# Second block of each expert two pieces behind the first, own tiles' router path first, output projection begun beside the last pieces

**Profiler page.** The page is one execution under the profiler, slowest core; times in us unless marked ns, Lnnn a source line. Parts: engine busy times, 40 slices in busy tenths (PEclk is TensorE's granted clock), DMA queues, the critical chain, the costliest instruction groups (busy, mean ns, idle before and its releaser), DMA issues.

```text
span 2681.8 us, 39780 instructions; the slowest of 8 cores (2602.0 to 2681.8 us)
## 1 busy us (share of the span) xinstructions
PE 2146.1 (80%) x12867; PEld 1206.5 (45%) x12867; DVE 953.7 (36%) x2025; ACT 974.2 (36%) x1930; POOL 577.9 (22%) x677
## 2 busy tenths in 40 slices
PE   1238889988998889888988899888988798976744
PEld 1225446444554446444644465445644464442311
DVE  4723342424233422333143324242334224421436
ACT  3313443434334443434243434443344324441000
POOL 0041222222222122212222222222222222221000
PEclk9759999999999999999998999999989999988877
DMA  8732999998999899999999999999898989999687
GB/s 276 148 71 49 179 177 175 161 182 160 177 168 178 164 178 171 172 174 169 165 179 176 157 172 173 182 170 179 165 175 168 184 149 179 180 177 306 175 253 217
DMA packets 112965, 470.10 MB, mean 175 GB/s; under 512 B 52848, under 2 KB 57200, under 8 KB 83056
## 3 DMA queue, kind: packets, MB, share of 16 engines
q0 software_dynamic: 95248, 386.26, 81.0%
q1 hardware_dynamic: 16240, 80.06, 8.6%
q10 hardware_dynamic: 1280, 1.25, 0.1%
HBM read 1373.41 MB, written 84.08 MB: 543 GB/s over the span
## 4 chain that ended last, share of the span: by engine, by line
PE 58%; DMA 26%; issue 6%; DVE 5%; ACT 3%; DVEq 1%; ACTq 1%; POOL 1%; another core or an unknown queue 0%; SPq 0%; POOLq 0%
DMA ring<-wall,widx 19%; PE PM L499 19%; PE PA L421 11%; PE PM L521 10%; PE PA L389 8%; PE PA L467 3%; DMA wring<-watt 3%; DMA xn_scr<-xn_tmp 2%; DMA attn_out<-ao_scr 2%; PE PM L478 1%; DVE resid L956 1%; PE PA L439 1%; PE PA L454 1%; PE PA L441 1%; PE PA L397 1%
## 5 line engine op out<-in xcount | busy, mean ns | idle before, releaser
L499 PE MATMUL PM<-ring,xT 128*128 128x384 bf16 x4096 | 762.9, 344 | 141.8 <-DMA ring<-wall,widx 138.8
L499 PEld LDWEIGHTS PM<-ring,xT 128*128 128x128 bf16 x4096 | 411.7, 102 | 453.8 <-issue 221.2
L521 PE MATMUL PM<-ring,hT 128*128 128x512 bf16 x1536 | 381.5, 402 | 81.8 <-DMA ring<-wall,widx 39.8
L421 PE MATMUL PA<-xnT,wring 128*128 128x512 bf16 x1536 | 347.6, 379 | 0.0
L1029 POOL DMA_INDIRECT ring<-wall,widx x192 | 197.1, 1027 | 691.1 <-PE PM L499 331.0
L619 ACT ACTIVATE sl<-gs 128x192 f32<-128x192 f32 x256 | 92.9, 363 | 674.6 <-DVE gs L921 659.1
L1024 POOL DMA_DIRECT2D ring<-wall x190 | 107.2, 564 | 810.4 <-PE PM L499 497.0
L521 PEld LDWEIGHTS PM<-ring,hT 128*128 128x128 bf16 x1536 | 152.9, 102 | 280.2 <-issue 131.4
L921 DVE TENSOR_SCALAR gs<-PM 128x192 f32<-128x192 f32 x256 | 91.3, 357 | 497.9 <-PE PM L499 489.4
L389 PE MATMUL PA<-wring,xnT 128*128 128x256 bf16 x2048 | 241.1, 276 | 28.3 <-issue 26.8
L928 DVE TENSOR_TENSOR gs<-gs,sl 128x192 f32<-128x192 f32 x256 | 91.7, 358 | 416.8 <-ACT sl L623 378.0
(11 more groups left out here) (121 smaller groups left out, 1915.8 us busy)
## 6 DMA issues: line engine op xcount, KB each, us to landing
ring<-wall POOLq DMA_DIRECT2D x190, 1536.0 KB
wring<-watt POOLq DMA_DIRECT2D x64, 512.0 KB
y4b<-y_scr SPq DMA_DIRECT2D x16, 2048.0 KB, 18.1
xstage<-x_tiles SPq DMA_DIRECT2D x16, 1024.0 KB, 16.2
resid<-x_tiles SPq DMA_DIRECT2D x1, 8192.0 KB, 31.0
out<-resid SPq DMA_DIRECT2D x16, 512.0 KB, 11.4
xn_scr<-xn_tmp SPq DMA_DIRECT2D x8, 512.0 KB, 10.9
ao_scr<-atst SPq DMA_DIRECT2D x32, 128.0 KB
```

The lines of the kernel that those rows point to most:

```text
L421: mm = tensor.matmul(out=PA[bank][:], lhsT=wring[w % NW][:, k * HD:(k + 1) * HD], rhs=xcols(k, tg * 512, 512), start=(k == 0), stop=(k == ...
L499: mm = tensor.matmul(out=PM[bank][:, 0:384], lhsT=xT[b % 2][:, k * P:(k + 1) * P], rhs=buf[:, k * 384:(k + 1) * 384], start=(k == 0), stop ...
L521: mm = tensor.matmul(out=PM[bank][:], lhsT=hT[:, j * P:(j + 1) * P], rhs=buf[:, j * 1024 + c * 512: j * 1024 + (c + 1) * 512], start=(j == ...
```

**Starting point.**

| | us |
|---|---|
| time, median of 3 runs | 2674.97 (2665.86 to 2689.62) |
| the profiled execution's own time | 2683.41 |
| its span on the slowest core (core 3) | 2681.8 |
| spans of the 8 cores | 2602.0 to 2681.8 |
| PE busy | 2146.1 (80% of the span) |
| DVE busy | 953.7 (36%) |
| ACT busy | 974.2 (36%) |
| GpSimd's DMA queue (q0) | 386.26 MB, 81.0% of 16 engines' span |
| mean granted TensorE clock, core 3 | 0.921 |

**Reference program.**

```python
xn = layernorm(x)                                    # x: (4, 2048, 2048) f32
qkv = xn @ W_qkv.T                                   # 16 heads of 128
q, k = rms_norm(rope(q)), rms_norm(rope(k))
attn = softmax(causal(q @ k.T / sqrt(128))) @ v
attn = attn @ W_o.T
w, idx = top_k(softmax(xn @ gate), 4)                # 32 experts, w divided by its sum
for e in experts:                                    # the tokens that chose e
    g, u = split(xn @ gate_up[e])                    # 2048 -> 2 * 768
    ffn += w[e] * ((u * silu(g)) @ down[e])          # 768 -> 2048
out = x + attn + ffn
```

**Modification.** The second block of an expert runs two pieces behind the first one, not one. The attention steps are spread over all but the last 22 expert steps, and the first 8 steps of the output projection stand beside the last 8 expert steps; its weights go through 11 buffers (4 of the attention's weight ring, 7 in the last ring buffers). The sums of the experts' rows run through 3 buffers (before: 4), and the output is stored from ScalarE's queue. In the prologue the staging buffers lie elsewhere (7 for the input, 4 for the normalized rows), so that three expert pieces are loaded early; stores of normalized rows move to ScalarE's queue, tables too, the evacuations of the other half's tiles go to ScalarE, and the router's selection follows tile 11, its placing tile 15.

```diff
 NW = 4
-NX = 9
+NX = 7
 FAR = 1 << 20
 LN_EPS = 1e-5
 RMS_EPS = 1.1920929e-07
...
     for e in range(NE):
         m, x = 2 * e, 2 * e + 1
         out.append(piece_step(m, 0))
         if e > 0:
-            out.append(("DN", m - 1, 1))
-        out += [("TX", x, 0), piece_step(m, 1), piece_step(x, 0), piece_step(m, 2), piece_step(x, 1),
-                piece_step(m, 3), piece_step(x, 2), ("HT", m, 0), piece_step(m, 4), piece_step(x, 3),
-                piece_step(m, 5)]
+            out += [("HT", m - 1, 0), piece_step(m - 1, 4)]
+        out.append(piece_step(m, 1))
+        if e > 0:
+            out.append(piece_step(m - 1, 5))
+        out += [("TX", x, 0), piece_step(m, 2), piece_step(x, 0), piece_step(m, 3), piece_step(x, 1),
+                ("HT", m, 0), piece_step(m, 4), piece_step(x, 2)]
         if e + 1 < NE:
             out.append(("TX", m + 2, 0))
-        out += [("HT", x, 0), piece_step(x, 4)]
-    return out + [("DN", NB - 1, 1)]
+        out += [piece_step(m, 5), piece_step(x, 3)]
+    return out + [("HT", NB - 1, 0), piece_step(NB - 1, 4), piece_step(NB - 1, 5)]
 
 
 LEAD = 16
-SPARE = 8
+SPARE = 22
 
 
 def schedule():
 
-    att, exp = attention_steps(), expert_steps()
-    slots = [i for i, st in enumerate(exp) if st[0] != "TX"][:-SPARE]
+
+    att, exp, wo = attention_steps(), expert_steps(), output_steps()
+    every = [i for i, st in enumerate(exp) if st[0] != "TX"]
+    slots, ends = every[:-SPARE], every[-NT:]
     out, pos = list(att[:LEAD]), LEAD
     for i, st in enumerate(exp):
         out.append(st)
-        if st[0] != "TX" and i <= slots[-1]:
+        if i in slots:
             upto = LEAD + -(-(slots.index(i) + 1) * (len(att) - LEAD) // len(slots))
             out += att[pos:upto]
             pos = upto
+        if i in ends:
+            out.append(wo[ends.index(i)])
     assert pos == len(att)
-    return out + output_steps()
+    return out + wo[NT:]
 
 
...
-    y4b = [at(f"y4b{i}", [P, 2 * D], F32, RING + i * 16384 if i < 3 else M0) for i in range(4)]
-    xstage = [at(f"xstage{i}", [P, D], F32, RING + i * 8192 if i < 7 else M0 + (i - 7) * 8192) for i in range(NX)]
-    xn_tmp = [at("xn_tmp0", [P, D], BF16, M0 + 16384), at("xn_tmp1", [P, D], BF16, M0 + 20480)]
+    y4b = [at(f"y4b{i}", [P, 2 * D], F32, off) for i, off in enumerate((RING, RING + 16384, M0))]
+    wend = [at(f"wend{i}", [P, 2048], BF16, RING + 32768 + i * 4096) for i in range(7)]
+    xstage = [at(f"xstage{i}", [P, D], F32, off) for i, off in enumerate(
+        (M0, M0 + 8192, AT, AT + 25600, RING + 36864, RING + 45056, RING + 53248))]
+    xn_tmp = [at(f"xn_tmp{i}", [P, D], BF16, off) for i, off in enumerate(
+        (M0 + 16384, M0 + 20480, WR + 8192, WR + 12288))]
     lnst = [at(f"lnst{i}", [P, 24], F32, C0 + i * 96) for i in range(2)]
     lnrow = [at(f"lnrow{i}", [P, 8], F32, C0 + 256 + i * 32) for i in range(4)]
...
+
+
+    def ln_evac_act(i, half):
+        return i >= NT or (half == 1 and i % 2 == 1)
 
 
     def w_piece(kind, u, v):
 
     def w_count(w):
         return 16 * (w // NW + 1)
+
+
+
+    def wo_buffer(j):
+        if j % 11 < 4:
+            return wring[j % 11], w_in[j % 11], w_count(48 + j % 11 + 4 * (j // 11))
+        return wend[j % 11 - 4], we_in[j % 11 - 4], 16 * (j // 11 + 1)
 
 
...
-        scalar.dma_start(out=identb[:], in_=constb_d[0]).then_inc(c_id, 16)
-        scalar.dma_start(out=fconst[:], in_=fconst_d[:]).then_inc(c_fc, 16)
         scalar.dma_start(out=trib[:], in_=constb_d[3]).then_inc(c_const, 16)
         scalar.dma_start(out=onesb2d[:], in_=constb_d[2]).then_inc(c_const, 16)
         scalar.dma_start(out=permb[:], in_=constb_d[1]).then_inc(c_const, 16)
         scalar.dma_start(out=maskm[:].rearrange("p (j t) -> p j t", t=P),
                          in_=mask_d[:].rearrange("j p t -> p j t")).then_inc(c_const, 16)
+        scalar.dma_start(out=rtc[:], in_=rtc_d[:]).then_inc(rt_in, 16)
+        scalar.dma_start(out=pay[:], in_=tokc_d[:]).then_inc(rt_in, 16)
+        scalar.dma_start(out=tab_d[:], in_=tab0_d[:]).then_inc(tab_pre, 16)
         scalar.wait_ge(c_fc, 16)
         for i in range(NTS + 1):
...
-                if i >= 2:
-                    bank, n = MU["LN", i - 2, 1]
+                if i >= 4:
+                    bank, n = MU["LN", i - 4, 1]
                     scalar.wait_ge(m_full[bank], n + 1)
-                    if i - 2 < NT:
-                        scalar.wait_ge(xs_st[i % 2], 16 * ((i - 2) // 2 + 1))
+                    if i - 4 < NT:
+                        scalar.wait_ge(xs_st[i % 4], 16 * ((i - 4) // 4 + 1))
                 scalar.drain()
-                scalar.activation(out=xn_tmp[i % 2][:], in_=xstage[i % NX][:], func=AF.Identity,
+                scalar.activation(out=xn_tmp[i % 4][:], in_=xstage[i % NX][:], func=AF.Identity,
                                   bias=row[:, 4:5], scale=row[:, 3:4]).then_inc(ln_out, 1)
+                if i < NT:
+                    scalar.wait_ge(ln_out, i + 1)
+                    scalar.dma_start(out=xn_d[i * P:(i + 1) * P, :], in_=xn_tmp[i % 4][:]).then_inc(xs_st[i % 4], 16)
                 if i == NTS - 2:
                     scalar.dma_start(out=rope[:, 0:TSEQ], in_=rope_d[0]).then_inc(c_rope, 16)
                     scalar.dma_start(out=rope[:, TSEQ:2 * TSEQ], in_=rope_d[1]).then_inc(c_rope, 16)
-            if i >= 1 and (i - 1) % 2:
-                bank, n = MU["LN", i - 1, 1]
-                scalar.wait_ge(m_full[bank], n + 1)
-                scalar.copy(out=x_half(1, i - 1), in_=half_in(bank)).then_inc(m_free[bank], 1)
-            if i == 12:
+            for half in range(2):
+                if i >= 1 and ln_evac_act(i - 1, half):
+                    bank, n = MU["LN", i - 1, half]
+                    scalar.wait_ge(m_full[bank], n + 1)
+                    scalar.copy(out=x_half(half, i - 1), in_=half_in(bank)).then_inc(m_free[bank], 1)
+            if i == 11:
                 scalar.wait_ge(rt_sub, 1)
                 scalar.activation(out=r_w[:], in_=r_w[:], func=AF.Exp).then_inc(rt_ex, 1)
         q = 0
                 q += 1
             elif kind == "DN":
                 act_dn(scalar, u, v)
+        for s in range(2 * NT):
+            half, tb = s // NT, s % NT
+            scalar.wait_ge(cmb_dve, s + 1)
+            a_read(scalar, "W", 2 * half, tb)
+            a_read(scalar, "W", 2 * half + 1, tb)
+            scalar.dma_start(out=out_d[tb][:, half * 1024:(half + 1) * 1024],
+                             in_=resid[:, tb * D + half * 1024:tb * D + (half + 1) * 1024]).then_inc(out_st, 16)
+        scalar.wait_ge(out_st, 16 * 2 * NT)
 
...
-            for half in range(2 - (i - 2) % 2):
-                bank, n = MU["LN", i - 2, half]
-                vector.wait_ge(m_full[bank], n + 1)
-                vector.tensor_copy(out=x_half(half, i - 2), in_=half_in(bank)).then_inc(m_free[bank], 1)
+            for half in range(2):
+                if not ln_evac_act(i - 2, half):
+                    bank, n = MU["LN", i - 2, half]
+                    vector.wait_ge(m_full[bank], n + 1)
+                    vector.tensor_copy(out=x_half(half, i - 2), in_=half_in(bank)).then_inc(m_free[bank], 1)
 
     def dve_cos(vector, h, t):
...
 
     def dve_sum(vector, s):
         half, tb = s // NT, s % NT
-        vector.wait_ge(y4_in[s % 4], 16 * (s // 4 + 1))
+        vector.wait_ge(y4_in[s % 3], 16 * (s // 3 + 1))
         cols = slice(tb * D + half * 1024, tb * D + half * 1024 + 1024)
         for j in range(4):
             vector.drain()
             add = vector.tensor_tensor(out=resid[:, cols], in0=resid[:, cols],
-                                       in1=y4b[s % 4][:, j * 1024:(j + 1) * 1024], op=ALU.add)
+                                       in1=y4b[s % 3][:, j * 1024:(j + 1) * 1024], op=ALU.add)
         add.then_inc(cmb_dve, 1)
 
     def run_vector(vector):
-        for i in range(13):
+        for i in range(12):
             dve_ln(vector, i)
         route_top4(vector)
-        dve_ln(vector, 13)
+        for i in range(12, NTS):
+            dve_ln(vector, i)
         route_places(vector)
-        for i in range(14, NTS + 2):
-            dve_ln(vector, i)
         vector.wait_ge(c_rope, 32)
-        q, late = 0, None
+        q, late, sums = 0, None, 0
         for kind, u, v in SCHED:
             if late is not None:
                 if late[0] == "GU":
                 if (u, v) == (0, 0):
                     vector.wait_ge(res_in, 16)
                 dve_w(vector, u, v)
-                if u % 2:
-                    dve_sum(vector, (u // 2) * NT + v)
+                if u > 0:
+                    upto = (u * NT + v + 1 - NT) * 2 // 3
+                    for s in range(sums, upto):
+                        dve_sum(vector, s)
+                    sums = upto
             elif kind == "TX":
                 bank, n = MU["TX", u, 0]
...
 
+    def load_wo(gpsimd, j):
+        buf, landed, count = wo_buffer(j)
```

(135 more changed lines are left out.)

**Effect.** New time over old: 0.9757, so faster.

The changed kernel took 2617.16 us (median of 4 runs, 2608.13 to 2621.64) against 2677.73 us of the kernel before in the same comparison; the ratio is 0.9757, 95% interval 0.9715 to 0.9798. That is 2.4% or 65 us faster, inside the stated range and 32 us above the stated 2585 us. In some executions of any of these kernels the cores of one die show a lower clock and the time is longer: ratios leave these out, medians include them, and gains in microseconds are worked out from the ratios with 2680 us as the kernel before.

A forecast was written before the change was run, and what follows sets the result against it. The prediction took the DMA queues to set the pace through most of the kernel, with only their idle time recoverable: 2675 - 45 - 35 - 20 = 2575 us, set at 2585 us for three engines' new order, range 2530 to 2655 us.

The forecast's parts named there:

- The loop's term: Expert loop: DMA idle share 0.04 of about 2,000 us is 80 us; half to two thirds comes back, 45 us.
- the 14.87 us, called a typical wait: Chain of waits in the loop: a typical TensorE wait for weight pieces, 14.87 us behind a conditional reload queued behind earlier pieces.
- The start's term: Prologue: four staging buffers and own tiles first bring the first projection and first expert block forward by 20 us.
- The end's term: Kernel's end: 53 us of idle DMA share; loading projection weights, residual and attention output earlier saves 35 us.
- The 10 us that the prediction added: Whole kernel: cost of three engines' new order, raising the summed 2575 us to the stated 2585 us.
- The rival that did not come: Fuller TensorE gets clock 0.90, not 0.95, costing some 90 us; time near 2715 us; slower by over 1%: 0.09.

**Why the prediction was right, and where it was wrong.**

The kernel became 2.4% faster (2617 against 2678 us), and the main cause is the lag: with the second block two pieces behind the first and nothing else changed, the kernel took 2631 us against 2687 us, 54 us less. It is the largest gain among the parts in the changed kernel too: with the lag alone undone there, about 34 us are lost. Before, the second block waited for a conditional reload that stood in GpSimd's DMA queue behind pieces needed only later. The reload carried about 4 bytes a packet, but took 13 to 15 us to land in the rows of the chain of waits. By the order of the steps, at most one piece stood behind it in the queue when it landed, and the queue ran empty now and then: the DMA share from 1200 to 2000 us was 0.96. With the lag, TensorE's waits for the reload fell from 162.5 to 7.0 us on core 1. With the reloads taken out altogether, and the order of before, the kernel took 2607 us: so it is the reload and its wait, not the distance between dependent steps, that the lag works on. The Trainium skill, "DMA: Bandwidth & Descriptors", section "Queues, rings and completion order", says, where it describes the queues of SyncE and ScalarE, that on each DMA engine descriptors are consumed in ring order; on GpSimd's queue, the 13 to 15 us of a transfer of tiny packets agree with that.

**The loop's term, 45 us, was right.** The prediction did not take back the waits (138.8 us) but the idle share of the DMA engines (0.04 of 2,000 us, so 80 us) and half to two thirds of it. With the lag alone the kernel gained 54 us, the loop measured 57 us less, and the DMA share from 1200 to 2000 us went from 0.96 to 1.00; in the changed kernel the lag is worth about 34 us. With the reloads left out altogether the gain was 81 us, about all of the idle time that had been counted. The waits for pieces fell from 162.5 to 92.8 us (core 1) and did not vanish: at a DMA share of 1.00 the rest of them is bandwidth, which no order of steps gives back. One reading was off, without harm to the sum: the 14.87 us, called a typical wait, is the reload's time from issue to landing; TensorE's own waits were 2.7 us in the mean and 5.8 us at most.

**The start's term, 20 us, was right on the cores that set the time.** The prediction had four staging buffers and the own tiles first bring the first projection and the first expert block forward by 20 us. With the changed prologue alone the kernel was 0.9% faster, 23 us with an interval of 14 to 33. The first projection came 26 us earlier on average. On cores 0 to 3, one of which was the slowest each time, the first expert block came 18.5 us earlier, on cores 4 to 7 not at all: there a weight load, now issued behind the 32 small scatters with which GpSimd writes the router's table, keeps TensorE waiting for 23 to 26 us. The prediction did not see this split. That the cores which gained are those which set the time was luck.

**The end's term, 35 us less, is the step that failed.** The prediction counted the idle share of the DMA engines in the end (53 us) and held that the new schedule would fill it. The end, from the last expert matmul on, did shrink from 217 to 165 us. But the eight projection steps stand among the last expert steps, behind a 16 us wait for the attention output. Those expert steps had all their weights; what depends on them, the scatter of the last rows and the read of 33.6 MB of expert rows that bounds the end, started later, and from 2400 to 2440 us the DMA share was 0.07. With only these eight steps moved behind the last piece the kernel took 2583 to 2599 us and the ratio is 0.9642 in place of 0.9757, about 31 us less time (some 10 to 52); with the attention spread as before as well it took 2586 us, ratio 0.9628, about 35 us less (19 to 50). So the hole in the DMA engines was moved, not filled. How much of it comes from the 16 us wait and how much from the 28 us of the eight steps, no run separates. The other parts of the end, 11 weight buffers, three sum buffers and the stores from ScalarE, gain what is left: 0.9628 against the sum of lag and prologue, 0.971, is 0.8%, some 22 us, with an uncertainty about as large. The traces support it: the end is 203.9 us with them and 230.5 us with the lag alone. So the changes to the end together cost about 13 us, where 35 us of gain had been forecast.

By parts this is 54 (lag) + 23 (prologue) + 22 (buffers of the end) - 35 (schedule) = 64 us, beside 65 us measured. The agreement proves nothing: the 22 and the 35 are differences between runs, taken so that the sum comes out. Only the lag and the prologue were measured alone, and parts do not simply add: in the changed kernel the lag is worth 34 us, not 54, and no run tells why. The 10 us that the prediction added for the new order on three engines were not measured either.

**The rival that did not come.** The strongest way to a slower kernel was that a fuller TensorE would get a clock of 0.90 in place of 0.95. With the lag alone, TensorE worked 723 of 800 us at a granted clock of 0.96, as with 700 of 800 us before, and at 0.97 in the window before it.

**What to carry to other kernels.**

Where a small conditional transfer shares an in-order queue with bulk loads, its landing time is the queue's backlog: leave one step more before waiting for it, or drop it where it moves nothing. What a reordering can give back is the idle time of the engine that bounds the stage (here 4% of DMA time), not the sum of the waits. Do not put work that can wait among the last steps that start the next bound stage, even if it fills TensorE: 28 us of projection beside the last pieces held back a DMA-bound read and cost about 31 us. Look at the two dies apart: the mean over all cores hid that only cores 0 to 3, one of which sets the time, gained at the start. And two traces that differ in several parts can hide a stage's gain, as here the loop's, behind work moved into it; only one part at a time shows it.

**What the runs showed of the hardware that was not expected.**

The line "HBM read" counts what the reloads ask for, not what is moved. It falls from 1373.41 MB to 769.43 MB without them; the 604 MB between are 192 pieces of 3.146 MB in f32, while the DMA packets differ by 0.11 MB. As bytes of one core, 1373 MB in 2682 us would be 512 GB/s. The Trainium skill, "DMA: Bandwidth & Descriptors", section "Where 436 GB/s comes from", gives 435 GB/s as the ceiling of a core's ports, which such a rate would pass; so the line is not to be read as traffic where indices fall outside the tensor.

While GpSimd issued 32 small scatters one after another, TensorE's matmuls started 1.7 to 4.3 us apart on core 1 from 140 us on, without waiting for any semaphore that the profile shows (1.31 and 1.43 us of "issue" in the rows below, of the timeline of the kernel after, up to 3.88 us later), but on core 4 of the other die (cores 4 to 7), beside the same scatters, 49 matmuls took 5.51 us.

```profile
141.31 0.27 PE L411 MATMUL PA<-wring,xnT 128*128 128x256 bf16 x1 [1.31 <-issue]
...
143.01 0.38 PE L411 MATMUL PA<-wring,xnT 128*128 128x256 bf16 x1 [1.43 <-issue]
143.31 0.97 POOL L1119 DMA_INDIRECT tab_scr<-pay,rowi  x1 [0.27 <-issue]
```

The kernel before shows the same: the first expert matmul starts at 246.6 to 250.8 us on cores 0 to 3 and at 216.7 to 220.3 us on cores 4 to 7. No run here tells why; it is left open.
